# One merged front with k stored as three parts, and a quantised FFN written out with its rounding one pair later

**Profile.** One profiled execution on the slowest core, in us unless ns is written; L12 is line 12 of the kernel. 1 busy time (PEld: TensorE's weight loads), 2 busy tenths in 40 slices (PEclk: granted clock), 3 DMA queues, 4 the chain that ended last, 5 costly groups with the idle time before them and its releaser, 6 DMA issues. The chain is left out here.

```text
span 1373.7 us, 25353 instructions
## 1 busy us (share of the span) xinstructions
PE 1147.1 (84%) x7394; PEld 634.9 (46%) x7394; DVE 1012.1 (74%) x2140; ACT 721.2 (52%) x1105; POOL 562.2 (41%) x821
## 2 busy tenths in 40 slices
PE   0665667899989998999999666699999969999984
PEld 0433455334434443444343344444444427888863
DVE  5997999788868886888784254477767627777788
ACT  0552222056656665666567442045656557777772
POOL 5455322013423331333222253346667571565663
PEclk9877898599999999999999787579999889999996
DMA  3333790001221211121100023112222115577542
GB/s 100 93 117 112 115 109 0 3 15 60 89 88 48 71 63 57 48 71 63 40 2 2 1 75 99 40 33 65 57 56 68 33 56 186 168 234 237 178 123 62
DMA packets 98595, 107.75 MB, mean 78 GB/s; under 512 B 16226, under 2 KB 76455, under 8 KB 98481
## 3 DMA queue, kind: packets, MB, share of 16 engines
q1 hardware_dynamic: 93488, 97.83, 26.1%
q0 software_dynamic: 4992, 8.48, 1.8%
HBM read 64.67 MB, written 42.63 MB: 78 GB/s over the span
## 5 line engine op out<-in xcount | busy, mean ns | idle before, releaser
L1105 ACT ACTIVATE a_probs<-a_pst 128x1024 f32<-128x1024 f32 (+4 forms) x544 | 417.9, 812 | 276.5 <-PE a_pst L1035 274.1
L1130 DVE TENSOR_REDUCE a_tops<-a_ps 128x1 f32<-128x512 f32 (+9 forms) x624 | 343.4, 589 | 77.4 <-PE a_ps L1004 73.0
L946 POOL TENSOR_SCALAR_AFFINE_SELECT a_probs<-a_probs 128x256 f32<-128x256 f32 (+3 forms) x384 | 181.7, 482 | 429.5 <-ACT a_probs L1105 426.3
L1004 PE MATMUL a_ps<-kp,qp 96*128 96x512 bf16 (+9 forms) x1280 | 313.4, 314 | 8.6 <-issue 6.6
L1035 PE MATMUL a_pst<-qp,kp 99*128 99x512 bf16 (+4 forms) x1088 | 264.4, 336 | 5.4 <-ACT a_probs L1105 4.6
L1058 PE MATMUL a_po<-a_probs,vh 128*32 128x512 f32 (+4 forms) x2176 | 233.6, 501 | 7.5 <-POOL a_probs L946 6.7
L1130 DVE TENSOR_REDUCE a_tops_lead<-a_ps 128x1 f32<-128x512 f32 x256 | 166.9, 685 | 39.4 <-PE a_ps L1004 36.9
L1004 PEld LDWEIGHTS a_ps<-kp,qp 96*128 96x128 bf16 x1280 | 115.0, 103 | 118.1 <-DVE a_tops_lead L1130 34.0
L1001 PE MATMUL a_ps<-mask_s,identb 128*128 128x128 bf16 (+8 forms) x624 | 148.5, 239 | 12.7 <-DVE a_tops L1130 4.7
L1035 PEld LDWEIGHTS a_pst<-qp,kp 99*128 99x128 bf16 (+1 forms) x1088 | 97.7, 101 | 79.1 <-ACT a_probs L1105 36.9
L1001 PEld LDWEIGHTS a_ps<-mask_s,identb 128*128 128x128 bf16 x624 | 60.1, 99 | 153.8 <-DVE a_tops L1130 90.3
(11 more groups left out here) (262 smaller groups left out, 1800.6 us busy)
## 6 DMA issues: line engine op xcount, KB each, us to landing
e_slot_w<-weight_parts SPq DMA_DIRECT2D x23, 1024.0 KB
weight_parts<-a_cut SPq DMA_DIRECT2D x18, 512.0 KB, 4.2
k_parts<-o SPq DMA_DIRECT2D x48, 128.0 KB
qp<-q_parts SPq DMA_DIRECT2D x64, 96.0 KB
kp<-k_parts SPq DMA_DIRECT2D x32, 192.0 KB
slot_rows<-empty_row SPq DMA_DIRECT2D x4, 1495.0 KB, 26.8
e_slot_x<-slot_rows SPq DMA_DIRECT2D x23, 260.0 KB, 3.6
a_raw<-in_wraw SPq DMA_DIRECT2D x18, 256.0 KB, 4.3
```

Of the source, the lines that this page charges most:

```text
L946: pool.affine_select(out=seen, in_=seen, compare_op=ALU.is_ge, fill=0.0, base=m0, pattern=[[0, 2], [1, mw]], channel_multiplier=-1 if laye ...
L1004: last = pe.matmul(bank[:, i * room:i * room + w], sb["qp"][slot][0:KROWS, j, f["qt"] * P:(f["qt"] + 1) * P], sb["kp"][slot][0:KROWS, j // ...
L1105: act.activation(probs[local % RING][0:st["rows"], 2 * part:2 * part + 2, st["off"]:CHUNK], p_st[part][0:st["rows"], :, st["off"]:CHUNK], ...
L1130: dve.tensor_reduce(out, scores, AX.X, ALU.max).then_inc(s["banks_read"], 1)
```

**Timings so far.**

- Median of 3 runs: 1368.36 us
- Profiled execution: time, span: 1375.63 us, 1373.7 us
- Busy share of the span: PE 84%, DVE 74%, ACT 52%, POOL 41%
- Statistics and weights: 0 to 31 us
- Projection loop, last seven chunks: 40 to 105 us, granted clock 0.76
- Quantised FFN: 113 to 240 us, granted clock 0.86
- First pass of attention on VectorE: 247.87 us

**Reference program.**

```python
# x: (4, 1024, 128) float32, 16 heads of 8
xn = layernorm(x)
x = x + attention0(xn) + ffn0(xn)          # causal; FFN 128 -> 352 -> 128
xn = layernorm(x)
x = x + attention1(xn) + experts(xn)       # strided keys; 8 experts, top 2, and a shared one

def attention0(x):
    q, k, v = split(x @ in_proj.T)         # q scaled by 8 ** -0.5
    return softmax(causal(q @ k.T)) @ v @ out_proj.T

def fp4_quant_dequant(x):                  # blocks of 16 along the last axis
    scale = max(max(abs(xb)) / 6, 1e-12)
    return nearest_of(0, .5, 1, 1.5, 2, 3, 4, 6)(abs(xb / scale)) * sign(xb) * scale

def ffn0(x):
    gate, up = fq(x) @ fq(w_gate).T, fq(x) @ fq(w_up).T
    return fq(silu(gate) * up) @ fq(w_down).T      # fq is fp4_quant_dequant
```

**Patch.** The two front stages become one, `first_projection`: statistics and their roots are taken batch by batch of 1024 tokens, and the chunks start after the first two batches' statistics. The weights are quantised on VectorE ahead of the last chunk's quantisation, and loaded by ScalarE's queue. The starting increments of the semaphores move from SyncE to TensorE. The q and k parts are subtracted on TensorE, in PSUM, with a product by minus the identity; ScalarE reads each part out of PSUM. k's parts are stored once each (three rows, last part first) and expanded when they are loaded. The scale of q moves into the exponential. In the FFN all loops are written out, the step `max(m, 1) * MAGIC` becomes ScalarE's `relu(MAGIC * m - MAGIC)`, rounding runs one pair later, TensorE adds x to the down product through the identity and ScalarE writes the sum back, TensorE reads the quantised input where it lies, and ScalarE clears qp. The hidden values, exponents, transposed values and down product have two buffers each.

```diff
+            def take_off(n, part, copied):              # TensorE
+                for i in range(2):
+                    pe.wait_ge(s[copied], 2 * n + i + 1)
+                    pe.matmul(p_qk[n % 2][i][:, :], sb["minus_identb"][:, :], parts[n % 2][i][:, part, :],
+                              start=False, stop=True, skip_group_check=True).then_inc(s["rests_done"], 1)
...
+            for n in range(CHUNKS + 1):                 # TensorE
+                if n < CHUNKS:
+                    turn_xn(n)
+                if n:
+                    take_off(n - 1, 0, "heads_done")
+                if n < CHUNKS:
+                    project(n)
+                if n:
+                    take_off(n - 1, 1, "middles_done")
+                    if n == CHUNKS:
+                        turn_weights()
+                    turn_xq(n - 1)
+                if n < CHUNKS:
+                    project_v(n)
...
+            for n in range(CHUNKS + 1):                 # ScalarE
+                if n < CHUNKS:
                     copy_xn(n)
+                if n:
+                    rest(n - 1, 1, "middles_done")
+                if n < CHUNKS:
+                    heads(n)
+                if n:
+                    rest(n - 1, 2, "tails_done")
+                    if n == CHUNKS:
+                        copy_weights()
                     copy_xq(n - 1)
+                if n < CHUNKS:
+                    copy_v(n)
...
+            statistics(0)                               # VectorE
+            statistics(1)
+            normalise(0)
+            for n in range(CHUNKS):
+                if n in (1, 3):
+                    statistics(2 + n // 2)
+                if n == CHUNKS - 1:
+                    weights()
+                if n + 1 < CHUNKS:
+                    normalise(n + 1)
+                x = blocks(xn[n % 2])
+                dve.wait_ge(s["xn_ready"], (n + 1) * CT)
+                fp4_scales(dve, x, am[:, :], sc[:, :], inv[:, :], s["xq_steps"], n * 10)
+                fp4_round(dve, x, blocks(xv), blocks(xm), inv[:, :], s["xq_steps"], n * 10 + 4)
...
-K_ROW_PARTS = (0, 0, 0, 1, 1, 2)
-Q_ROW_PARTS = ((0, 3), (3, 2), (5, 1))
+ROW_PARTS = ((0, 3), (3, 2), (5, 1))
+Q_ORDER, K_ORDER = range(PARTS), range(PARTS - 1, -1, -1)
...
 # quantised_ffn, TensorE
+                pe.matmul(p_down[i % 2][:, 0:2 * P], sb["ident"][:, :],
+                          sb["x"][:, 2 * i:2 * i + 2, :].rearrange("p a e -> p (a e)"),
+                          start=True, stop=False, skip_group_check=True)
...
+            gate_up(0)
+            for i in range(PAIRS + 3):
+                if i + 1 < PAIRS:
+                    gate_up(i + 1)
+                if 0 <= i - 2 < PAIRS:
+                    turn(i - 2)
+                if 0 <= i - 3 < PAIRS:
+                    down(i - 3)
...
 # ScalarE
+            def magic(i):
+                act.wait_ge(s["hidden_steps"], scaled(i, EXPONENTS))
+                act.activation(flat(hm[i % 2]), flat(hm[i % 2]), ACT.Relu, bias=sb["minus_magic"][:, 0:1], scale=MAGIC)\
+                    .then_inc(s["magic_done"], 1)
+
+            def clear(g, half):
+                act.activation(sb["qp"][g][0:KROWS, 2 * half:2 * half + 2, :],
+                               sb["identb"][0:KROWS, 0:1].unsqueeze(2).broadcast_to([KROWS, 2, T]), ACT.Copy, scale=0.0)\
+                    .then_inc(s["operand_cleared"], 1)
...
+            silu(0)
+            for i in range(PAIRS + 3):
+                if i + 1 < PAIRS:
+                    silu(i + 1)
+                if i < 2 * GROUPS:
+                    clear(i // 2, i % 2)
+                if 0 <= i - 2 < PAIRS:
+                    copy(i - 2)
+                if i < PAIRS:
+                    magic(i)
+                if 0 <= i - 3 < PAIRS:
+                    add(i - 3)
...
 # VectorE
+            def quantise(i):
+
+                v, m = flat(hv[i % 2]), flat(hm[i % 2])
+                dve.wait_ge(s["magic_done"], START + i + 1)
+                dve.scalar_tensor_tensor(v, m, MAGIC, v, ALU.add, ALU.add).then_inc(step, 1)
+                dve.wait_ge(step, rounded(i, ROUNDED))
+                dve.scalar_tensor_tensor(v, v, -MAGIC, m, ALU.add, ALU.subtract).then_inc(step, 1)
+
+            for i in range(PAIRS + 1):
+                if i < PAIRS:
+                    scale(i)
+                if i:
+                    quantise(i - 1)
```

More of the change, by code:

```diff
@@ L150, in fp4_rescale @@
     return eng.tensor_tensor(out, v, scale.unsqueeze(2).broadcast_to([v.shape[0], v.shape[1], FPB]), ALU.mult)
[L153 to L268, removed]
-            fp4_rescale(dve, wv[:, :, :], wsc[:, :], wn[:, :, :]).then_inc(w_step, 1)
-        @block.tensor
-        def _(pe):
-            pe.wait_ge(shaped, 2)
-            pe.wait_ge(w_step, 10)
-            for n in range(2):
-                for t in range(3):
-                    last = pe.transpose(gt[n][:, t * P:(t + 1) * P], flat[:, (3 * n + t) * P:(3 * n + t + 1) * P],
-                                        sb["ident"][:, :])
-                last.then_inc(w_turned, 1)
-            for t in range(3):
-                cols = min(P, INNER - t * P)
-                last = pe.transpose(gt[2][0:cols, t * P:(t + 1) * P],
-                                    flat[:, 6 * P + t * P:6 * P + t * P + cols], sb["ident"][:, :])
-            last.then_inc(w_turned, 1)
-        @block.scalar
-        def _(act):
-            act.wait_ge(w_turned, 1)
-            act.activation(sb["wg"][:, :], gt[0][:, 0:INNER], ACT.Copy)
-            act.wait_ge(w_turned, 2)
-            act.activation(sb["wu"][:, :], gt[1][:, 0:INNER], ACT.Copy)
-            act.wait_ge(w_turned, 3)
-            act.activation(sb["wd"][:, 0:2, :], gt[2][:, 0:FULL].rearrange("p (t n) -> p t n", n=P),
-                           ACT.Copy)
-            act.activation(sb["wd"][0:REST, 2, :], gt[2][0:REST, FULL:FULL + P], ACT.Copy)
@@ L320, in split_parts, with store_parts @@
     pool.tensor_tensor(parts[:, 2, :], rest, parts[:, 1, :], ALU.subtract).then_inc(step, 1)
-K_ROW_PARTS = (0, 0, 0, 1, 1, 2)
-Q_ROW_PARTS = ((0, 3), (3, 2), (5, 1))
-LOADS = 2 * (len(Q_ROW_PARTS) + 1)
-Q_STORES, K_STORES = 16 * PARTS, 16 * len(K_ROW_PARTS)
-def store_parts(sp, where, rows, parts, first, count, stored):
-    for row, part in enumerate(rows):
+ROW_PARTS = ((0, 3), (3, 2), (5, 1))
+Q_ORDER, K_ORDER = range(PARTS), range(PARTS - 1, -1, -1)
+LOADS = 4 * len(ROW_PARTS)
+STORES = 16 * PARTS
+def store_parts(sp, where, order, parts, first, count, stored):
+    for row, part in enumerate(order):
         dst = where[:, row, :, :, bass.ds(first, count)].rearrange("g d a t -> g (d a) t")
@@ L342, in load_operands @@
         r0 = PROWS * odd
-        for product, n in Q_ROW_PARTS:
+        for product, n in ROW_PARTS:
+            rows = slice(r0 + product * D, r0 + (product + n) * D)
             src = dram[f"q{layer}"][2 * g + odd, 0:n, :, :, bass.ds(b * T, T)].rearrange("n d a t -> (n d) a t")
-            sp.dma_start(sb["qp"][g][r0 + product * D:r0 + (product + n) * D, odd:GH:2, 0:T], src).then_inc(loaded, 16)
-        src = dram[f"k{layer}"][2 * g + odd, :, :, :, bass.ds(b * keys, keys)].rearrange("n d a t -> (n d) a t")
-        sp.dma_start(sb["kp"][g][r0:r0 + PROWS, :, 0:keys], src).then_inc(loaded, 16)
+            sp.dma_start(sb["qp"][g][rows, odd:GH:2, 0:T], src).then_inc(loaded, 16)
+            src = dram[f"k{layer}"][2 * g + odd, PARTS - n:PARTS, :, :, bass.ds(b * keys, keys)].rearrange("n d a t -> (n d) a t")
+            sp.dma_start(sb["kp"][g][rows, :, 0:keys], src).then_inc(loaded, 16)
 def qk_parts(sb):
@@ L388, in normalise_project, with _ @@
         block = ctx.enter_context(nc.Block())
+        @block.sync
+        def _(sp):
+            x_view = io["x"].rearrange("b (g p) e -> p (b g) e", p=P)
+            for b in range(B):
+                tiles = slice(b * T // P, (b + 1) * T // P)
+                sp.dma_start(X[:, tiles, :], x_view[:, tiles, :]).then_inc(x_in[b], 16)
+                if b == 0:
+                    sp.dma_start(sb["wqkv"][:, :], io["wqkv"]).then_inc(qkv_in, 16)
+            loads = [(sb["wout"][:, :], io["wout"]),
+                     (sb["wq1"][:, :], io["wq1"]), (sb["wk1"][:, :], io["wk1"]), (sb["wv1"][:, :], io["wv1"]),
+                     (sb["wo1"][:, :], io["wo1"]), (sb["wconv"][:, :, :], io["wconv"]),
+                     (sb["gw"][:, :], io["gate_w"]), (sb["gbias"][:, :], io["gate_bias"]),
+                     (sb["bo"][:, :], io["bo"])]
+            for dst, src in loads:
+                sp.dma_start(dst, src).then_inc(sb["later_in"], 16)
+            sb["later_loads"] = len(loads)
+            for n in range(CHUNKS - 1):
+                store_qk(sp, sb, dram, n, n % 2)
@@ new lines, in _, with root @@
+        @block.gpsimd
+        def _(pool):
+            def root(b):
+                tiles = slice(b * BT, (b + 1) * BT)
+                pool.wait_ge(moment_steps, 6 * (b + 1))
```

(213 more changed lines are left out.)

239 lines of the change are left out of this document (103 added, 136 removed).

**Estimate beforehand.** It took VectorE to bound the kernel up to 248 us; 19 us from the front and 24 from the FFN, in all 43 to 45, gave 1324 us, 8 in 10 between 1308 and 1341.

**Outcome.** New time over old: 0.9655, so faster.

The changed kernel takes 1320.24 us (median of 4 runs, 1318.72 to 1326.73) against 1368.73 us (median of 4, one run more than above): 48.5 us less, ratio 0.9655, 95% interval 0.9629 to 0.9681. The profiled execution took 1321.23 us with a span of 1319.5 us.

A forecast was written before the change was run, and what follows sets the result against it.

The forecast's parts named there:

- the savings on VectorE: Front and FFN: VectorE needs about 6.6 us a chunk, not 9.3, and a pair falls from 7.9 to about 6.2 us.
- The subtractions on GpSimd slow the normalising pass: Front: the pass takes 0.60 us for two tiles with GpSimd idle, 3.91 for four while GpSimd subtracts q and k parts.
- TensorE becomes the limit of the front, 8 us a chunk, 19 us gained: Front: 5.85 us busy, 1.5 for four products, plus a copy wait; FFN's first product at about 94 us, not 113.62.
- A pair of the FFN falls to 6.2 us, 24 us gained: FFN: VectorE's pair falls from 7.9 us; sixteen pairs with 3 us of filling take 102 us, not 126.3.
- The clears were priced at 11 us: FFN: GpSimd's clears of qp lengthen VectorE's scale step from 190 to 902 ns, sixteen times; removing them gains 11 us.
- The tail stays some 7 us: Behind the FFN's pairs, before the attention: the tail keeps its some 7 us.
- The halved k stores are off the path: Front: storing k's parts half as often was given no gain in time.
- The ways to a slower kernel that it named: Front and FFN: table reloads and queues waiting for each other would give about 1376 us; slower had chance 0.03.
- A reload of ScalarE's table twice a pair between relu and silu: FFN: Relu and Silu reload ScalarE's table twice a pair; part of the slower case of about 1376 us.
- A front of 12 us a chunk, by queues that wait for each other: Front: in-order TensorE and ScalarE queues wait for each other, 12 us a chunk; part of the case of about 1376 us.
- The loads of the operands have slack: Attention: loads of its operands have slack; no loss was put on them.
- everything behind gets the same work: Attention and experts behind the first 248 us get the same work and were carried over unchanged.

**Why the prediction was right, and where its steps missed.**

The prediction was 1324 us, range 1308 to 1341, and the kernel takes 1320.24 us. The direction held, and so did the savings on VectorE; that TensorE would then limit the front, that the halved stores lay off the path, and that everything behind would stay as it was, did not. The total came so near by luck: 57.6 us and not some 44 were won by the start of the attention, and 8.9 were lost behind it, which the prediction had put at nothing.

**Main cause.** The change takes work off VectorE and GpSimd in two stages that VectorE's chain bounds, and gives it to TensorE and ScalarE, which had room. By the traces it moves the start of the attention from 247.87 to 190.28 us: 30.0 us in the front, 28.8 in the FFN, less 1.2 in the step between. With four subtractions of a scratch buffer on GpSimd in each of six chunks, the kernel took 1336.4 us, 16.2 more; with the clears of the operands put back on GpSimd, 1329.71 us, 9.5 more (8.9 by its trace); with the exponent step alone back on VectorE, a pair took 6.59 us and not 5.90, and the span grew by 10.1 us. With the old FFN behind the new front the attention started at 217.83 us, so the two stages add up.

Of the front's 30.0 us, the trace puts 22.2 on the eight chunks themselves. The earlier start of the first normalising pass, 11.76 us and not 32.83, is 21.1 us, but 14.2 of them come back inside the loop, as the weights (9.3 us) and two batches of statistics (2.4 us each); the last 0.8 us lie between the last chunk and the FFN. The earlier start was not tried by itself, and neither was the FFN's addition of x on TensorE; what both are worth is read from the traces alone.

**"The subtractions on GpSimd slow the normalising pass": right.** It was 3.91 us for four tiles and is 1.11 us now, and subtractions on GpSimd whose results nobody reads bring it back to 3.55 us.

**"TensorE becomes the limit of the front, 8 us a chunk, 19 us gained": wrong.** The chunk is VectorE's, 6.27 us, below even the 6.6 us reckoned for VectorE. The term that was mis-sized is TensorE's. It was 5.85 us a chunk, taken from a loop with a granted clock of 0.76, plus 1.5 us for four more products: 7.35 us busy. The new loop ran at 0.96, one pass of the q projection took 735 ns and not 1069, and with the four products in it TensorE was busy 5.1 us a chunk. (The 9.3 us of an old chunk were read a little low too: from pass to pass it is (96.91 - 39.81)/6 = 9.5 us.) Behind that, three terms were too large: the first normalising pass starts at 11.76 us and not 14; seven chunks with the two late statistics take 51.9 us and not 56; weights and last chunk take 78.3 - 63.7 = 14.6 us and not 19: the weights 9.3 as priced, the last chunk 5.3, since its normalising pass had run ahead of the weights. The front gave 30.0 us.

**"A pair of the FFN falls to 6.2 us, 24 us gained": right, a little small.** It is 5.90 us, and 28.8 us were gained. Besides the addition of x and the exponent step, the gap ahead of the addition went (0.17 us), and the exponent mask and the first rounding pass overlap, since they belong to different pairs. The clears were priced at 11 us; three of the four, put back, cost 9.5. TensorE, put at 5.8 us a pair and so close behind VectorE, was busy 75.77/16 = 4.7 us.

**"The tail stays some 7 us": wrong by a little.** From the last rounding to the attention's first reduction it was 7.93 us and is 9.16.

**"The halved k stores are off the path": wrong.** The step meant that halving them would give nothing. In the old loop, at 9.3 us a chunk, neither VectorE nor ScalarE waited for nine stores. At 6.27 us a chunk nine are on the path, and halving k's is what keeps them off it: with k's three parts stored twice the kernel took 1329.73 us, 9.5 more, and VectorE waited 8.0 us for TensorE, which waited for ScalarE, which waited for the stores. Part of the front's gain needs the three-part k.

**The ways to a slower kernel that it named did not come.** A reload of ScalarE's table twice a pair between relu and silu: the trace after has a table load (1.28 us) ahead of the FFN, at 80.39 us, and no other until 189.85 us, behind it. A front of 12 us a chunk, by queues that wait for each other: 6.27 us.

**"The loads of the operands have slack", "everything behind gets the same work": right for the first layer, wrong between the layers.** For the first layer the last load is issued at 138.84 us, 50 us ahead of its first use. Between the layers the 16 further load issues, about 0.7 us each, keep SyncE's queue 35.4 us where it was 22.9, the next q stores stand behind them, and GpSimd waits 18.1 us for them and not 9.3. The stage takes 92.7 us and not 83.8. With k of the second layer stored in six rows again, and all else as changed, the kernel took 1307.59 us, and the stage 82.5 us. So 57.6 us were won, 8.9 given back, and 48.5 remain by the medians.

**What stays open.** The profiled spans differ by 54.2 us, 5.5 more than 57.6 - 8.9: the first attention was 1.5 us longer in the profile after, and the second 6.8 us shorter, though their engines have the same work, with granted clocks of 0.50 and 0.87 at its start before and 0.59 and 0.96 after. What sets the clock there was not tried. The profiled execution of before was also 7 us over its median, so part of this may belong to that one execution. The kernel with the second layer's k in six rows was 12.7 us faster and its stage 10.2 us; the other 2.5 us are not accounted for either.

**What to carry to other kernels.**

Before work is taken from a bound VectorE, look at what GpSimd does in the same microseconds: here a VectorE row three times as long as the same row elsewhere was a wait for GpSimd (3.91 us and 1.11), and such a row can be worth more than the work that one would take off VectorE. A stage that is made a third shorter can put transfers on the path that had room before, as it would have with nine stores a chunk here, so reprice them at the new pace. Busy times of TensorE are carried over together with the granted clock of their loop. And when a shared helper gets more, smaller transfers, count the issues at each of its callers: between the layers the loads went from 32 issues to 48 for the same bytes, and GpSimd, which waited behind that queue, made the stage 8.9 us longer.

**What the runs showed of the hardware.**

A load issue on SyncE's queue between the layers took 0.6 to 0.8 us whatever it moved: before, three loads of q (96, 64 and 32 KB) 2.17 to 2.24 us together and one of k (64 KB) 0.60; after, each of these q loads 0.61 to 0.84 us, and the k loads of a third of the size (32, 21 and 11 KB) 0.60 to 0.80. In the Trainium skill, Perfetto Trace Analysis, section "DMA Instruction — HWDGE (DVE, Sync)", such a row covers lock wait, descriptor generation and the semaphore push, and not the movement of data; the trace agrees in that the row's length does not follow the bytes.

A clear that only writes (96x4096 bf16, 3.51 us) held VectorE's tensor-scalar step of 0.19 us for 3.14 us, but the reduction of 0.89 us that ran over its start was not longer.

The granted clock rose from 0.76 to 0.96 in a loop in which TensorE's busy share rose from 63% (40.92 of 65 us) to 72% (30.84 of 43 us): TensorE got four more products a chunk, and a chunk took 5.1 us of its time and not 5.85. What raised the clock no run here isolates.
